# DFT, inverse and depthwise steps taken two at a time, with two banks for the depthwise products and two for the convolution

## The diff under test

Steps are 40 instead of 41. From step 20 on, in passes that hold a convolution, the spectral work of steps n and n + 1 is taken together in step n, and step n + 1 has none. TensorE then issues all of step n's convolution, DFT n, inverse n and n + 1, dw n and n + 1, DFT n + 1, and then the convolution of n + 1 and n + 2 in one stretch. DFTs 18 and 19 stay single. The dw product has two banks (`m % 2`) where it had one, and the convolution two where it had three. In a pair ScalarE, VectorE and GpSimd take the conv work of the step first and the pair behind it, each in a set order; from step 20 on VectorE adds both halves of a finished accumulation in the same step.

```diff
--- before.py
+++ after.py
@@ -41,7 +41,7 @@
 ADDS = (4, 6, 10, 14, 15, 16)
 MACS = K9 * 3
 AHEAD = 5
-CONV_BANKS = 3
+CONV_BANKS = 2
 BN_N = 6
 POOL_MIXES = 4
 POOL_PARTS = 2
@@ -68,8 +68,8 @@
 SIDE = 2 * PAD7 * SROWS
 UQ = 4
 UNITS = BR * PC // UQ
-STEPS = 41
-WIN_STEP, DFT_STEP, IDFT_STEP, DW_STEP = 9, 18, 20, 25
+STEPS = 40
+WIN_STEP, DFT_STEP, IDFT_STEP, DW_STEP = 9, 18, 20, 24
 XBN_STEP = 6
 STATS_STEP = 13
 GN2_STEP = 1
@@ -77,13 +77,20 @@
 
 
 CONV_WEIGHT = [20 if n == 0 else 3 if n < DFT_STEP else 16 if n < IDFT_STEP else 14 if n < DW_STEP
-               else 10 if n < DFT_STEP + GROUPS else 12 if n < IDFT_STEP + GROUPS else 9 for n in range(STEPS)]
+               else 10 if n < DFT_STEP + GROUPS else 12 for n in range(STEPS)]
 CONV_TO = [round(ACCS * MACS * sum(CONV_WEIGHT[:n]) / sum(CONV_WEIGHT)) for n in range(STEPS + 1)]
 
 
 def finished(n):
 
     return range(CONV_TO[n] // MACS, CONV_TO[n + 1] // MACS)
+
+
+def taken(n, conv):
+
+    if not conv or n < IDFT_STEP:
+        return (n,)
+    return () if n % 2 else (n, n + 1)
 
 
 FINISH = {a: n for n in range(STEPS) for a in finished(n)}
@@ -165,8 +172,8 @@
         two_ps = [ps("two_ps0"), ps("two_ps1")]
         inv_ps = [ps("inv_ps0"), ps("inv_ps1")]
         win_ps = [*two_ps, *inv_ps]
-        dw_ps = ps("dw_ps")
-        stat_ps = dw_ps[:, 2 * NPATCH:2 * NPATCH + 4]
+        dw_ps = [ps("dw_ps0"), ps("dw_ps1")]
+        stat_ps = dw_ps[0][:, 2 * NPATCH:2 * NPATCH + 4]
 
 
         zeroed, tap_loads, table_loads, const_loads = sem("zeroed"), sem("tap_loads"), sem("table_loads"), sem("const_loads")
@@ -410,6 +417,14 @@
                 pool.tensor_tensor(x_lo[:, a % PARTS, :, PAD9:PAD9 + W], xt[:, a % 2, :, :],
                                    x_hi[:, a % PARTS, :, PAD9:PAD9 + W].bitcast(F32), ALU.subtract).then_inc(lo_ready, 1)
 
+            def weigh(last, m):
+
+                if 0 <= m < GROUPS:
+                    pool.wait_ge(gelu1, GROUPS * last + m + 1)
+                    pool.tensor_tensor(spectrum[0:NFR, m % YRING], spectrum[0:NFR, m % YRING],
+                                       fft2_col[0:NFR, GC * m:GC * (m + 1)].unsqueeze(2).broadcast_to([NFR, GC, NPATCH]),
+                                       ALU.mult).then_inc(weighted, 1)
+
             def inverse_std(gn, veps, rstd, i):
                 pool.wait_ge(veps, i + 1)
                 pool.tensor_tensor(gn[:, 6:7], gn[:, 5:6], minus_half[:, :], ALU.pow).then_inc(rstd, 1)
@@ -419,13 +434,6 @@
                 for n in range(STEPS):
                     if spectral and n == GN2_STEP + 4:
                         inverse_std(gn2, veps2, rstd2, last)
-                    m = n - DFT_STEP
-                    if spectral and 0 <= m < GROUPS:
-
-                        pool.wait_ge(gelu1, GROUPS * last + m + 1)
-                        pool.tensor_tensor(spectrum[0:NFR, m % YRING], spectrum[0:NFR, m % YRING],
-                                           fft2_col[0:NFR, GC * m:GC * (m + 1)].unsqueeze(2).broadcast_to([NFR, GC, NPATCH]),
-                                           ALU.mult).then_inc(weighted, 1)
                     if prep and n == STATS_STEP + 7:
                         inverse_std(gn1, veps1, rstd1, it + 1)
                     for i, s in new_chunks(it, n - 2, conv, prep):
@@ -433,6 +441,8 @@
                     for i, a in ahead(it, n, conv, prep):
                         transform(i, a)
                         split_low(i, a)
+                    for step in (taken(n, conv) if spectral else ()):
+                        weigh(last, step - DFT_STEP)
 
             pool.wait_ge(zeroed, 7)
             inverse_std(gn1, veps1, rstd1, 0)
@@ -467,6 +477,29 @@
                     act.wait_ge(out_done, UNITS * i + u - 1)
                 nc.scalar.activation(turned[:, u % 2].rearrange("p e m -> p (e m)"), two_ps[u % 2][:, :], ACT.Copy).then_inc(turn_ready, 1)
 
+            def odd_to_z(last, m):
+
+                if 0 <= m < GROUPS:
+                    act.wait_ge(idft_done, GROUPS * last + m + 1)
+                    if m >= ZRING:
+                        act.wait_ge(dw_done, GROUPS * last + m - ZRING + 1)
+                    for to, pixels in halo_parts(m, 1):
+                        nc.scalar.activation(to, pixels, ACT.Copy).then_inc(z_odd, 1)
+
+            def gelu_pixels(last, m):
+
+                if 0 <= m < GROUPS:
+                    act.wait_ge(dw_done, GROUPS * last + m + 1)
+                    for a in range(2):
+                        nc.scalar.activation(pix[:, 2 * m + a, :], dw_ps[m % 2][:, NPATCH * a:NPATCH * (a + 1)], ACT.Gelu,
+                                             bias=bdw_col[:, 2 * m + a:2 * m + a + 1]).then_inc(gelu2, 1)
+
+            def gelu_spectrum(last, m):
+
+                if 0 <= m < GROUPS:
+                    act.wait_ge(scaled, 2 * GROUPS * last + 2 * (m + 1))
+                    nc.scalar.activation(spectrum[0:NFR, m % YRING], spectrum[0:NFR, m % YRING], ACT.Gelu).then_inc(gelu1, 1)
+
             def one_pass(it, parity, seen, conv, prep, spectral, output):
                 last = it - 1
                 for n in range(STEPS):
@@ -481,26 +514,21 @@
                         nc.scalar.activation(xbn[:, r].rearrange("p c (y x) -> p y c x", y=PATCH),
                                              xb[:, 1 - parity, PATCH * r:PATCH * (r + 1), :].rearrange("p y (c x) -> p y c x", c=PC),
                                              ACT.Identity, bias=gn2[:, 7:8], scale=gn2[:, 6:7]).then_inc(xbn_ready, 1)
-                    m = n - IDFT_STEP
-                    if spectral and 0 <= m < GROUPS:
-                        act.wait_ge(idft_done, GROUPS * last + m + 1)
-                        if m >= ZRING:
-                            act.wait_ge(dw_done, GROUPS * last + m - ZRING + 1)
-                        for to, pixels in halo_parts(m, 1):
-                            nc.scalar.activation(to, pixels, ACT.Copy).then_inc(z_odd, 1)
-                    m = n - DFT_STEP
-                    if spectral and 0 <= m < GROUPS:
-
-                        act.wait_ge(scaled, 2 * GROUPS * last + 2 * (m + 1))
-                        nc.scalar.activation(spectrum[0:NFR, m % YRING], spectrum[0:NFR, m % YRING], ACT.Gelu).then_inc(gelu1, 1)
-                    m = n - DW_STEP
-                    if spectral and 0 <= m < GROUPS:
-                        act.wait_ge(dw_done, GROUPS * last + m + 1)
-                        for a in range(2):
-                            nc.scalar.activation(pix[:, 2 * m + a, :], dw_ps[:, NPATCH * a:NPATCH * (a + 1)], ACT.Gelu,
-                                                 bias=bdw_col[:, 2 * m + a:2 * m + a + 1]).then_inc(gelu2, 1)
+                    steps = taken(n, conv) if spectral else ()
+                    if len(steps) < 2:
+                        for step in steps:
+                            odd_to_z(last, step - IDFT_STEP)
+                            gelu_pixels(last, step - DW_STEP)
+                            gelu_spectrum(last, step - DFT_STEP)
                     for i, a in ahead(it, n, conv, prep):
                         split_high(i, a, isinstance(i, int) and i == 0 and a < PARTS)
+                    if len(steps) == 2:
+                        gelu_spectrum(last, n - DFT_STEP)
+                        odd_to_z(last, n - IDFT_STEP)
+                        odd_to_z(last, n + 1 - IDFT_STEP)
+                        gelu_pixels(last, n - DW_STEP)
+                        gelu_pixels(last, n + 1 - DW_STEP)
+                        gelu_spectrum(last, n + 1 - DFT_STEP)
 
             act.wait_ge(zeroed, 7)
             act.wait_ge(gauss_ready, 1)
@@ -688,6 +716,28 @@
                     for t in range(each * s, each * (s + 1)):
                         v.bn_stats(st2[:, t, :], x1_flat[:, parity, YB * W // BN_N * t:YB * W // BN_N * (t + 1)]).then_inc(bn2, 1)
 
+            def scale_spectrum(last, m):
+
+                if 0 <= m < GROUPS:
+
+                    dve.wait_ge(dft_done, GROUPS * last + m + 1)
+                    if m >= YRING:
+                        dve.wait_ge(idft_done, GROUPS * last + m - YRING + 1)
+                    for p in range(2):
+                        v.tensor_tensor(spectrum[0:NFR, m % YRING].rearrange("f c (n p) -> f p c n", p=2)[:, p],
+                                        two_ps[p][0:NFR, 0:GC * NPOS].rearrange("f (c n) -> f c n", c=GC),
+                                        fft1_col[0:NFR, GC * m:GC * (m + 1)].unsqueeze(2).broadcast_to([NFR, GC, NPOS]),
+                                        ALU.mult).then_inc(scaled, 1)
+
+            def to_z(last, m):
+
+                if 0 <= m < GROUPS:
+                    dve.wait_ge(idft_done, GROUPS * last + m + 1)
+                    if m >= ZRING:
+                        dve.wait_ge(dw_done, GROUPS * last + m - ZRING + 1)
+                    for to, pixels in halo_parts(m, 0):
+                        v.tensor_copy(to, pixels).then_inc(z_even, 1)
+
```

(127 more changed lines are left out.)

## What the kernel has to compute

```python
# x: (16, 32, 96, 96) float32
x = x + conv9x9(_gn(x), gaussian_kernels(L0_weight), pad=4) + L0_bias     # 32 -> 32 channels

h = _gn(x)                                        # group norm, 16 groups
h = conv1x1(h, w_in) + b_in                       # 32 -> 64 channels
hp = patches of 8x8                               # 12 x 12 patches
f = rfft2(hp) * fft1
y = gelu(concat(f.real, f.imag))                  # exact gelu
f2 = complex(yr, yi) * fft2
h = irfft2(f2)
h = depthwise7x7(h, w_dw, pad=3) + b_dw
h = gelu(h)
x = x + conv1x1(h, w_out) + b_out                 # 64 -> 32 channels
```

## Baseline

| | before |
|---|---|
| median of three runs | 1856.41 us |
| profiled execution | 1853.89 us |
| its span | 1851.7 us |
| TensorE matmul busy | 1728.8 us (93%) |
| VectorE busy | 1230.9 us (66%) |
| ScalarE busy | 872.3 us (47%) |
| GpSimd busy | 620.5 us (34%) |
| mean granted TensorE clock | 0.993 |

### Its profile

The page is one execution under the profiler, slowest core; times in us unless marked ns, Lnnn a source line. Parts: engine busy times, 40 slices in busy tenths (PEclk is TensorE's granted clock), DMA queues, the critical chain, the costliest instruction groups (busy, mean ns, idle before and its releaser), DMA issues.

```text
span 1851.7 us, 39602 instructions
## 1 busy us (share of the span) xinstructions
PE 1728.8 (93%) x14208; PEld 1445.6 (78%) x14208; DVE 1230.9 (66%) x2833; ACT 872.3 (47%) x1954; POOL 620.5 (34%) x683
## 2 busy tenths in 40 slices
PE   0499999999999999999999999999999999999996
PEld 0497887878788787878878788887878878788865
DVE  7858577584856748476684857658485775848563
ACT  2215536264453626445363544626355362644554
POOL 2324334142433414243241423424143341424121
PEclk9999999999999999999999999999999999999979
DMA  7122233323223332322333232233422333223222
GB/s 135 18 52 55 56 66 84 65 70 70 68 59 69 76 75 66 71 63 61 65 83 79 59 69 61 72 66 76 86 55 56 69 80 65 71 46 73 57 68 68
DMA packets 219803, 125.29 MB, mean 68 GB/s; under 512 B 118744, under 2 KB 217432, under 8 KB 217432
## 3 DMA queue, kind: packets, MB, share of 16 engines
q1 hardware_dynamic: 219608, 122.76, 30.5%
HBM read 23.59 MB, written 18.87 MB: 23 GB/s over the span
## 4 chain that ended last, share of the span: by engine, by line
PE 43%; issue 24%; POOL 16%; DVE 11%; ACT 4%; DMA 1%; POOLq 1%; SPq 0%; DVEq 0%; ACTq 0%
PE conv_ps L827 18%; POOL yg L426 9%; PE dw_ps L915 8%; PE inv_ps L850 6%; POOL x_lo L410 3%; PE two_ps L840 3%; DVE patches L707 3%; PE two_ps L890 2%; DVE st L621 2%; PE two_ps L877 2%; PE inv_ps L900 2%; PE inv_ps L877 1%; POOL xt L401 1%; ACT yg L495 1%; ACT z L490 1%
## 5 line engine op out<-in xcount | busy, mean ns | idle before, releaser
L827 PE MATMUL conv_ps<-x_hi,taps_lo 128*128 128x288 f32 x1728 | 568.0, 329 | 0.0
L827 PE MATMUL conv_ps<-x_hi,taps_hi 128*128 128x288 f32 x1728 | 534.6, 309 | 21.1 <-DVE taps_lo L785 21.1
L827 PE MATMUL conv_ps<-x_lo,taps_hi 128*128 128x288 f32 x1728 | 539.1, 312 | 0.0
L426 POOL TENSOR_TENSOR yg<-yg,fft_col 80x576 f32<-80x576 f32 x256 | 292.6, 1143 | 442.2 <-ACT yg L495 441.9
L490 ACT ACTIVATE z<-inv_ps 64x288 f32<-64x288 f32 (+2 forms) x768 | 302.2, 393 | 162.4 <-PE inv_ps L900 146.5
L727 DVE COPY z<-inv_ps 64x288 f32<-64x288 f32 (+2 forms) x768 | 331.2, 431 | 70.2 <-PE inv_ps L900 53.9
L827 PEld LDWEIGHTS conv_ps<-x_hi,taps_hi 128*128 128x128 f32 x1728 | 328.0, 190 | 54.0 <-issue 27.2
L827 PEld LDWEIGHTS conv_ps<-x_hi,taps_lo 128*128 128x128 f32 x1728 | 327.7, 190 | 30.2 <-issue 24.2
L827 PEld LDWEIGHTS conv_ps<-x_lo,taps_hi 128*128 128x128 f32 x1728 | 327.8, 190 | 24.6 <-issue 23.8
L410 POOL TENSOR_TENSOR x_lo<-xt,x_hi 128x288 fp32r<-128x288 f32 x192 | 153.2, 798 | 459.2 <-ACT x_hi L461 459.2
L717 DVE TENSOR_TENSOR yg<-two_ps,fft_col 80x288 f32<-80x288 f32 x512 | 208.8, 448 | 141.5 <-PE two_ps L890 140.3
(11 more groups left out here) (107 smaller groups left out, 1783.8 us busy)
## 6 DMA issues: line engine op xcount, KB each, us to landing
zside<-z SPq DMA_DIRECT2D x768, 78.0 KB, 2.8
x<-in_x_dram SPq DMA_DIRECT2D x64, 288.0 KB, 5.9
xb<-x SPq DMA_DIRECT2D x256, 72.0 KB, 2.1
out_dram<-xb SPq DMA_DIRECT2D x64, 288.0 KB, 4.3
dw<-in_dw_taps_dram SPq DMA_DIRECT2D x4, 1024.0 KB, 15.0
wout<-in_w_out_dram SPq DMA_DIRECT2D x8, 4.0 KB, 1.9
zside<-in_c_grid_dram SPq DMA_DIRECT2D x1, 121.5 KB, 2.1
xb<-in_l_weight_dram SPq DMA_DIRECT2D x4, 12.0 KB, 1.6
```

The costliest lines, as they stand in the source:

```text
L426: pool.tensor_tensor(spectrum[0:NFR, m % YRING], spectrum[0:NFR, m % YRING], fft2_col[0:NFR, GC * m:GC * (m + 1)].unsqueeze(2).broadcast_t ...
L827: done = mm(conv_ps[a % CONV_BANKS][:, 0:CN], taps[:, j, dx, :], data[:, j, :, dx:dx + W], start=(i == 0), stop=(i == MACS - 1))
```

## Measured

The kernel now needs 2.3% less time.

| | before | after |
|---|---|---|
| median | 1856.54 us (4 runs) | 1815.08 us (4 runs, 1812.87 to 1815.58) |
| span of the profiled execution | 1851.7 us | 1812.7 us |
| TensorE matmul busy | 1728.8 us (93%) | 1673.6 us (92%) |
| VectorE / ScalarE / GpSimd busy | 1230.9 / 872.3 / 620.5 us | 1200.1 / 847.8 / 619.4 us |
| mean granted TensorE clock | 0.993 | 0.990 |

The ratio after to before is 0.9772, 95% interval 0.9755 to 0.9789: 41.5 us less. TensorE has the same 14208 matmuls in both.

The account below looks back on a forecast made before the run. TensorE was taken to bound the kernel where the change acts. From 1856 us, less 48 (trips) and 8 (dw bank), plus 15 (waits), the sum was 1815 us; the prediction was 1816 us, range 1798 to 1846 us.

Parts of the forecast that it names:

- A trip costs 0.29 us, 48 us in all: On TensorE, 11 return trips between convolution and spectral matmuls fall away per pass: 3.2 us a pass, 48 us over 15 passes.
- three slow starts about the convolution: On TensorE, last conv matmul before a DFT, last four dw matmuls, first conv matmul: about 0.09 + 0.10 + 0.10 us.
- The second dw bank takes away most of 10.2 us, put at 8 us: On TensorE, the second bank removes most of the 10.2 us for which dw waited for ScalarE; 8 us in the sum.
- Tighter hand-overs cost 1 us a pass, 15 us in all: Where VectorE's spectral part and its other work in a pair coincide, TensorE waits 1 us a pass, 15 us in all.
- the chain scale, gelu, weight: Starting last on VectorE, it makes the next pair's second inverse wait; within the 1 us a pass put for waits.
- The DFT that was to wait for the scale of its partner: In a pair, DFT n + 1 waits for the scale of DFT n; within the 1 us a pass put for waits.

## Afterwards

### Why the prediction was right, and where its terms were off

The main cause is what was forecast: in a step TensorE goes from the convolution to the DFT, inverse and dw matmuls and back, each such return trip costs about 0.34 us in slow starts that no view marks as a wait, and pairs take 11 of 21 trips out of a pass. 11 x 15 x 0.34 is 56 us of 1856. The price is measured: with 11 more trips put into each pass of the kernel before (with two dw and two conv banks), on TensorE alone, a pass rose from 108.48 to 112.24 us, and the time from 1841.4 to 1900.8 us (measured on two chips).

The forecast was 1816 us and the time is 1815.08 us, but so close an agreement is partly luck: every term was sized too small, and the errors cancelled.

- *A trip costs 0.29 us, 48 us in all.* Too small. It summed three slow starts about the convolution, and left out that those among the small matmuls fall away too: 16 inverse matmuls in a row take 1.03 us where twice 8 took 1.08. The measured 0.34 us makes 56 us.
- *The second dw bank takes away most of 10.2 us, put at 8 us.* Too small. Of the 10.2 us marked, 6.3 us lie in the tail, where other waits took the place of a part. In the passes the mark was only a part of the wait: dw stood 1.00 and 0.84 us behind the last two inverses of a pass where 0.54 is usual. With two dw and two conv banks alone a pass became 0.85 us shorter and the span 12.4 us (the median 15.6 us, to 1841.36 us); with two conv banks alone the kernel took 1855.06 us, no less than before.
- *Tighter hand-overs cost 1 us a pass, 15 us in all.* Too small, and only half of the place was right. The second inverse of a pair does wait for the chain scale, gelu, weight, as forecast, in two of the eight pairs that have inverses, 0.94 us a pass; with three quarters of the weighting left out the time fell by 13.8 us, to 1801.27 us. The DFT that was to wait for the scale of its partner does so only in the tail (4.2 us marked). What was not seen is dw: in the last two pairs of a pass it starts on average 0.68 and 0.24 us late, first for ScalarE and then for the DMA that lays out `zside`. Together 1.9 us a pass, some 27 us in all, as the last pass with a convolution has only 0.8 us of them. No run altered ScalarE's set order in a pair, but its timeline after points to it:

```profile
951.44 0.44 ACT L471 ACTIVATE x_hi<-xt 128x288 fp32r<-128x288 f32 x1 [2.09 <-POOL xt L408]
953.63 0.45 ACT L471 ACTIVATE x_hi<-xt 128x288 fp32r<-128x288 f32 x1 [1.75 <-POOL xt L408]
954.10 2.49 ACT L487 ACTIVATE z<-inv_ps 64x288 f32<-64x288 f32 x6
956.62 1.20 ACT L494 ACTIVATE pix<-dw_ps,bdw_col 128x144 f32<-128x144 f32 x4
```

and TensorE's, behind its stretch of convolution:

```profile
956.49 0.30 PE L870 MATMUL conv_ps<-x_hi,taps_hi 128*128 128x288 f32 x1
957.41 0.47 PE L941 MATMUL dw_ps<-z,dw 128*64 128x144 f32 x4 [0.63 <-ACT pix L494]
```

  The inverses to be copied were issued from 949.46 to 951.1, but ScalarE does the convolution's `x_hi` first and stood twice in front of it, 3.8 us in all, while GpSimd was late with `xt`; the copies and the gelus behind it emptied the dw banks when TensorE wanted one already, and dw started 0.92 us behind the last convolution matmul instead of 0.23.
- *The tail was left out.* It grew by 2.2 us: with two dw and two conv banks alone it was 3.5 us shorter (1.5 us of that with two conv banks alone), but in the changed kernel dw waits in it for the DMA of `zside`, 7.7 us in five waits, one of them 4.1 us. That dw now follows its inverse by four steps instead of five may explain it, as with two banks and five steps there is one such wait, of 3.1 us; no run changed that alone.

The books close for a pass: 109.33 us before, less 0.85 (dw bank) and 3.76 (11 trips, at the price that they had when they were added), plus 1.9 (new late starts), is 106.6 us, and a pass took 106.57. Over the whole the terms are 56 us for the trips and 12 for the bank, against 27 for late starts and 2 for the tail: 39 us, as the spans differ (1851.7 and 1812.7 us).

The Trainium skill, "TensorE: Matmul & The Clock Gate", section "Step-by-step: what each phase is for", says that the drain of one matmul overlaps the fill of the next, so that in a stream they stand as far apart as they have columns. For 288 columns at 2.4 GHz that makes 0.120 us, an estimate from this section. The trace agrees only roughly, with 0.136 us from one convolution matmul to the next within a stretch, and the measured number is the one to use. Where the kind changes, the trace shows 0.22 to 0.24 us for the same matmul, at either end of a stretch.

With every step single again, but the changed order on the other engines kept, the kernel took 1880.91 us: once in every pass an inverse then waited 2.1 us for GpSimd's weight. The pairs and the order of the other engines belong together; the order alone would have been a loss.

### What to carry to other kernels

Where one engine is busy throughout and waits for nothing, read the starts at the borders between kinds of instructions: a slow hand-over that recurs some hundred times is a term of its own, and batching the same work in fewer, longer stretches takes it out without removing an instruction. Count the borders that really go (pairs without an inverse had none inside), and set against them the waits that a longer stretch brings to the engines behind it. Size a wait by the start it delays, against the same start undisturbed, rather than by its mark.

### What the runs showed of the hardware

- The marked waits of TensorE show only a part of what a late hand-over costs: 0.29 us marked where dw started 0.46 us late and nothing where it was 0.30 us late; 7.1 us marked for the inverse where taking most of the weighting away gave 13.8 us. In the case of 0.29 us the inverse started at 968.98 and dw at 969.98. The mark counts from the end of the inverse, 968.98 + 0.71 = 969.69, but matmuls overlap, and an undisturbed dw starts 0.54 us behind the inverse, at 969.52. So this mark is 0.17 us short.
- A change between the 128x128 convolution matmuls (fp32r) and the 64- or 80-column ones (fp32) and back costs 0.34 us (with 11 more of them a pass took 112.24 us instead of 108.48). The slow starts at the two ends of a convolution stretch, 0.22 to 0.24 us, were the same with 3, 7, 10 and 20 matmuls in it. Whether the number format or the shape makes them was not told apart.
- With every step of the changed kernel single again, TensorE stood 2.13 us in front of an inverse, and the granted clock, 1.00 (2.4 GHz) until then and in the 1.63 us behind the wait, was 0.54 in the next stretch, near the lower level of 1.2 GHz. Windows of TensorE (busy, matmuls, clock, DMA share, GB/s) around one case:

```profile
986.58:990.61 4.03, 1.90 (x15) 1.00 0.47 119
990.61:992.24 1.63, 1.63 (x25) 1.00 0.00 0
992.24:995.23 2.99, 2.99 (x14) 0.54 0.22 53
```

  The 12 convolution matmuls from 992.24 on took 2.99 us instead of 1.83 us. Behind 8 of the 13 waits of that length in these passes such a stretch took 2.7 to 3.2 us; the wait with what followed it then cost some 3 us. Behind the other 5 it took 1.84 or 1.85 us.
